# A macaron block with NF4 feed-forwards: four places of its order of work are rewritten

## The chip, the core and the metric

The kernel runs on one core of a Trainium2 chip. The metric is the device time of one launch in microseconds: the median of three runs. The core has five engines with a queue of instructions each: TensorE (PE, matrix products and transposes), VectorE (DVE), ScalarE (ACT), GpSimd (POOL) and SyncE (SP), which here issues all DMAs. An engine walks its queue in order; semaphores make it wait for the others.

## The reference

x is [1, 1024, 512] in float32. The block is "macaron": half a feed-forward, attention, half a feed-forward, each on a layer norm of its input and added to it. Both feed-forwards use the same weights, given as 4-bit NF4 codes with one scale for each 64 weights.

```python
def _L0_ffn_ref(x, gate_q, gate_absmax, up_q, up_absmax, down_q, down_absmax):
    Wg = dequant_nf4(gate_q, gate_absmax, (M, HD))      # M 1792, HD 512
    Wu = dequant_nf4(up_q, up_absmax, (M, HD))
    Wd = dequant_nf4(down_q, down_absmax, (HD, M))
    h = silu(x @ Wg.T) * (x @ Wu.T)
    return h @ Wd.T

def _L0_attn_ref(x, qkv_w, qkv_b, out_w, out_b):        # 32 heads of 16
    q, k, v = split(x @ qkv_w + qkv_b)
    q, k = rope(q), rope(k)
    scores = q @ k.T / 4 + (1 - causal) * -66504.0
    return softmax(scores) @ v @ out_w + out_b

x = x + 0.5 * _L0_ffn_ref(layernorm(x), ...)
x = x + _L0_attn_ref(layernorm(x), ...)
x = x + 0.5 * _L0_ffn_ref(layernorm(x), ...)
```

## The kernel before

Rows of x are taken in 8 tiles of 128 (xn, xturn and xsplit norm them, transpose them on PE and split them). Every float32 product is made of three products of a high and a low half (fp32r), which is why matmul lines come in threes (L1262 to L1264 for gate and up, L1280 to L1282 for down).

The hidden size is 14 tiles of 128. The weights come in 21 units: 14 hold one hidden tile of gate and up, 7 hold two tiles of down. A unit is made once, in the first feed-forward, in this way: SP loads its codes; POOL shifts them (L631, t_code); ACT evaluates seven "lines" of them (L772 for A1 and B1, into PSUM banks; L777 for A2, A3, B2, B3, B4); DVE merges them (neg, L953 to L964; pos, L970 to L981); POOL scales the sum (sum, L642 and L646, w_scaled); PE transposes it (turn, L1241, always into the same two PSUM banks, so a turn waits for the split of the turn before); ACT takes the high half (L784) and DVE the low half (L986), together called split, into one of three ring buffers wT; SP stores that to HBM (spill, L485, weights_split). SP also brings stored down units back into the ring (bring, L492). The second feed-forward reloads all units from HBM.

A slot m of the first call works on hidden tile m, in two parts of 512 rows of x: gate m 0 and gate m 1 are 24 matmuls for the gate and up of part 0 and part 1 each (items `("gate", m, part, side)`), then silu (ACT, L791) and hid (DVE, L994). The slots 3, 6 and 9 (`AHEAD`) make one unit of down in addition, and that extra unit is turned two slots later, in slots 5, 8 and 11. `FFN_PLAN` is a list of all of this, written out by hand; each engine walks the list and takes what is its own, so a place in the list is a place in up to four queues. SP has its own loop over the units: codes of n+3, spill of n−1, and the brings.

In attention, q and k are computed in QKV (`QKV_PLAN`), split, stored to HBM (L580 and following, qk_rows) and loaded again as stacks: for a group g of 4 heads, `load_stack` (L549, its DMAs are of L556) fills stack_q and stack_k with 12 DMAs of 128 KB, `load_ones` (L561) adds rows of ones. There are three pairs of stack buffers. Of each query row the largest score must be known: 40 maximum tiles for a group (PE L1411 to L1417, then a reduction on DVE, L1107, maxima), negated, turned into rows (max_rows, PE L1428, ACT L867) and sent by SP in four DMAs of 4 KB (`load_max_rows`, L570) into a row of stack_q, half by half (half 0 is query rows 0 to 511). Then a group has 12 steps: scores (PE L1466), exp (ACT L892), the product with v (PE L1481); steps 0 to 3 are of half 0, steps 4 to 11 of half 1. The 40 maximum tiles of group g+1 are laid between the steps of group g; those of group 0 stand in QKV and behind it. `group_plan(g)` writes that list.

## Time and profile before

| | |
|---|---|
| three runs, us | 971.76, 972.5, 975.21 (median 972.5) |
| the profiled execution, us | 974.51 |
| its span, us | 972.8 |
| mean granted clock of TensorE | 0.945 |
| busy: PE, DVE, ACT, POOL | 90%, 58%, 46%, 27% of the span |
| chain that ended last | PE 64%, DVE 14%, ACT 8%, issue 6%, DMA 4%, POOL 2%, SPq 1% |

The page cuts the span into 40 slices of 24.3 us and gives for each the busy tenths of an engine and PE's granted clock (9 is 90% or more):

```profile
PE   1789797899699899879999999999898999999997
DVE  5788888988436686764788888876173111112232
ACT  6778777878424132204566666666612010101210
PEclk9989898989899999865899999999899999999999
```

Roughly the first eleven slices are the first feed-forward, the 18th to 20th the passage into attention, where the clock has its lowest tenths, and the last dozen the second feed-forward. A time is read as follows: the span of a group is only on the path if nothing else ran beside it, so the chain and the waits are read before the sums.

### The profile page before, as it was taken

What the parts mean: (1) busy time and instruction counts of PE and PEld (TensorE: products, weight loads), DVE (VectorE), ACT (ScalarE), POOL (GpSimd) and SP (SyncE); (2) the same over time, 40 slices, a digit from 0 to 9 for tenths busy, and PEclk for the clock granted to TensorE, in tenths of its full rate; (3) what the DMA queues carried; (4) which work ended last, traced back from release to release, by engine and by line L of the source; (5) the groups of instructions that cost most, each with busy time, mean ns of one, the idle gap of its engine ahead of it and who ended that gap; (6) DMA issues with size and microseconds to landing.
All of it is one profiled execution on the core that took longest, in us unless ns stands there. A gap on an engine that the chain in (4) does not pass through costs nothing.

```text
span 972.8 us, 13280 instructions
## 1 busy us (share of the span) xinstructions
PE 874.9 (90%) x4938; PEld 641.7 (66%) x4938; DVE 565.4 (58%) x938; ACT 446.3 (46%) x598; POOL 262.1 (27%) x297
## 2 busy tenths in 40 slices
PE   1789797899699899879999999999898999999997
PEld 0668686677588687545545554554386888888885
DVE  5788888988436686764788888876173111112232
ACT  6778777878424132204566666666612010101210
POOL 4344554446521265501133423122100000000000
PEclk9989898989899999865899999999899999999999
DMA  6243335272438042475044314500021222323555
GB/s 183 87 151 130 131 130 173 87 238 94 167 114 281 15 160 102 137 97 92 9 60 67 52 24 60 68 3 2 1 87 44 87 87 95 122 86 130 177 213 172
DMA packets 38537, 102.51 MB, mean 105 GB/s; under 512 B 12478, under 2 KB 16446, under 8 KB 31294
## 3 DMA queue, kind: packets, MB, share of 16 engines
q1 hardware_dynamic: 38476, 101.69, 35.8%
q8 instruction: 39, 0.64, 0.3%
q14 instruction: 22, 0.18, 0.1%
HBM read 68.63 MB, written 32.65 MB: 104 GB/s over the span
## 4 chain that ended last, share of the span: by engine, by line
PE 64%; DVE 14%; ACT 8%; issue 6%; DMA 4%; POOL 2%; SPq 1%; DVEq 0%; ACTq 0%; POOLq 0%
PE ps L1481 7%; PE ps L1262 6%; PE ps L1264 6%; PE ps L1263 6%; PE ps L1411 6%; PE ps L1280 5%; PE ps L1281 5%; PE ps L1282 5%; PE ps L1466 4%; ACT lines L777 3%; DVE maxima L1107 3%; DMA stack_q<-max_rows 2%; PE ps L1428 2%; DVE ps L953 2%; ACT ps L772 2%
## 5 line engine op out<-in xcount | busy, mean ns | idle before, releaser
L1107 DVE TENSOR_REDUCE maxima<-ps 128x1 f32<-128x512 f32 (+3 forms) x320 | 186.1, 630 | 57.7 <-PE ps L1417 36.6
L892 ACT ACTIVATE probs<-ps 128x1024 f32<-128x1024 f32 (+1 forms) x192 | 148.8, 809 | 109.9 <-PE ps L1466 107.9
L1262 PE MATMUL ps<-xT_hi,wT 128*128 128x512 f32 x448 | 180.4, 403 | 10.6 <-DVE wT L986 7.0
L1264 PE MATMUL ps<-xT_lo,wT 128*128 128x512 f32 x448 | 177.5, 396 | 0.0
L1263 PE MATMUL ps<-xT_hi,wT 128*128 128x512 f32 x448 | 177.5, 396 | 0.0
L1411 PE MATMUL ps<-stack_k,stack_q 48*128 48x512 f32 (+3 forms) x384 | 128.7, 421 | 3.0 <-DVE maxima L1107 1.3
L994 DVE TENSOR_TENSOR hid<-silu_g,ps 128x512 f32<-128x512 f32 (+1 forms) x56 | 38.3, 685 | 144.6 <-PE ps L1264 130.7
L738 POOL TENSOR_SCALAR_AFFINE_SELECT probs<-probs 128x256 f32<-128x256 f32 x128 | 51.9, 407 | 216.2 <-ACT probs L892 213.4
L1466 PE MATMUL ps<-stack_q,stack_k 50*128 50x512 f32 (+3 forms) x384 | 101.2, 427 | 8.2 <-DMA stack_q<-max_rows 6.8
L1262 PEld LDWEIGHTS ps<-xT_hi,wT 128*128 128x128 f32 x448 | 86.6, 193 | 29.2 <-DVE wT L986 7.6
L777 ACT ACTIVATE lines<-t_code 128x1024 f32<-128x1024 bf16 x105 | 105.4, 1048 | 0.4 <-DVE ps L970 0.4
L1411 PEld LDWEIGHTS ps<-stack_k,stack_q 48*128 48x128 f32 x384 | 65.4, 200 | 60.0 <-DVE maxima L1107 46.9
L1264 PEld LDWEIGHTS ps<-xT_lo,wT 128*128 128x128 f32 x448 | 86.0, 192 | 18.4
L1263 PEld LDWEIGHTS ps<-xT_hi,wT 128*128 128x128 f32 x448 | 86.5, 193 | 17.6
L1280 PE MATMUL ps<-wT,hs 128*128 128x512 f32 x224 | 88.9, 397 | 9.7 <-POOL hs L451 7.8
L791 ACT ACTIVATE silu_g<-ps 128x512 f32<-128x512 f32 x56 | 33.1, 591 | 127.5 <-PE ps L1264 127.5
L1281 PE MATMUL ps<-wT,hs 128*128 128x512 f32 x224 | 87.9, 392 | 0.0
L1282 PE MATMUL ps<-wT,hs 128*128 128x512 f32 x224 | 87.7, 392 | 0.0
L1481 PE MATMUL ps<-probs,v_ext 128*32 128x512 f32 (+3 forms) x768 | 85.7, 520 | 1.2 <-POOL probs L738 0.9
L642 POOL TENSOR_TENSOR w_scaled<-lines 128x1024 f32<-128x1024 f32 x21 | 50.3, 2394 | 105.5 <-DVE lines L981 100.9
L1466 PEld LDWEIGHTS ps<-stack_q,stack_k 50*128 50x128 f32 x384 | 53.3, 195 | 35.5 <-ACT probs L892 17.9
L772 ACT ACTIVATE ps<-t_code 128x512 f32<-128x512 bf16 x84 | 48.5, 597 | 49.3 <-DVE lines L964 44.0
(113 smaller groups left out, 1313.0 us busy)
## 6 DMA issues: line engine op xcount, KB each, us to landing
wT<-weights_split SPq DMA_DIRECT2D x35, 1024.0 KB, 4.8
weights_split<-wT SPq DMA_DIRECT2D x21, 1024.0 KB, 4.3
stack_q<-qk_rows SPq DMA_DIRECT2D x42, 128.0 KB
stack_k<-qk_rows SPq DMA_DIRECT2D x42, 128.0 KB
qk_rows<-qk_hi SPq DMA_DIRECT2D x16, 256.0 KB, 2.0
qk_rows<-qk_lo SPq DMA_DIRECT2D x16, 256.0 KB, 2.0
codes<-in_L_ffn_gate_q SPq DMA_DIRECT2D x14, 256.0 KB, 2.8
codes<-in_L_ffn_up_q SPq DMA_DIRECT2D x14, 256.0 KB, 3.0
```

The lines of the kernel that those rows point to most:

```text
L777: act.activation(lines[:, LINE_SLOT[name], :], t_code[:, n % 2, :], ACT.Copy, bias=sign * b, scale=sign * a).then_inc(lines_ready, 1)
L892: act.activation(probs[step % 3][pair][:, :, c:HALF], ps[:, 2 * pair:2 * pair + 2, c:HALF], ACT.Exp, scale=float(D) ** -0.5).then_inc(exp_ ...
L1107: dve.tensor_reduce(maxima[:, c // BANK, st, heads[0]:heads[-1] + 1:2], ps[:, side_bank(item), 0:len(heads) * width].rearrange("p (j n) -> ...
L1262: pe.matmul(bank, w[0], xT_hi[:, kt, cols], start=kt == 0, stop=False)
L1263: pe.matmul(bank, w[1], xT_hi[:, kt, cols], start=False, stop=False)
L1264: ins = pe.matmul(bank, w[0], xT_lo[:, kt, cols], start=False, stop=kt == KT - 1)
L1280: pe.matmul(bank, a[0], w[0], start=first and j == 0, stop=False)
L1281: pe.matmul(bank, a[1], w[0], start=False, stop=False)
L1282: ins = pe.matmul(bank, a[0], w[1], start=False, stop=last and j == 1)
L1411: ins = pe.matmul(ps[:, bank, end - width:end], stack_q[g % 3][rows, a, st * P:(st + 1) * P], stack_k[g % 3][rows, a, c:c + width], start= ...
L1466: ins = pe.matmul(ps[:, 2 * pair + j, c:HALF], stack_k[g % 3][rows, pair, kt * P:(kt + 1) * P], stack_q[g % 3][rows, pair, half * HALF + c ...
L1481: ins = pe.matmul(ps[32 * j:32 * (j + 1), PV_BANK, c:HALF], v_ext[:, kt, GH * g + j, :], probs[step % 3][j // 2][:, j % 2, c:HALF], start= ...
```

## The change

Four places are rewritten; no arithmetic changes.

1. The opening of the first feed-forward. POOL's copy ident_bf16 and its memset of ones move from ahead of the plan to behind rstd 1, and its wait for the first scales from ahead of the plan to ahead of sum 0. Unit 1 has its lines B3 and A1 and its neg ahead of xn 0, and its pos and sum ahead of xturn 4. Slot 0 is written out: silu and hid of part 0, gate 0 1 0, turn 1, split 1, gate 0 1 1.
2. In slots 5, 8 and 11 the turn and split of the extra unit move from ahead of gate m 0 to behind hid m 0, and the first half of gate m 1 stands between them and the turn and split of the next unit.
3. SP issues the brings that belong between two made units after the store of the earlier one, where it issued them one unit before.
4. Attention. The stack buffers have other places, so that stack 1 can be loaded in QKV (ones at qk unit 11, halves at units 12 and 14). The first max_rows of group 0 is sent before SP waits for the last units and before stack 2, and the second one before ones 2, stack 2, out_bias and raw_wo. The last 16 of the 40 maximum tiles of group 0 (`LED`) move from ahead of group 0 into its steps 0 to 2, its second max_rows from step 0 to step 3, and all 40 of group 1 into steps 3 to 11.

The diff, with what is cut marked by "...":

```diff
-        stack_q, stack_k = ([at(f"stack_{x}{n}", kib + 8 * (x == "k"), [P, 2, S], F32R)
-                             for n, kib in enumerate((0, 28, 116))] for x in "qk")
-        wo = [at("wo_hi", 16, [P, KT, E], F32R), at("wo_lo", 132, [P, KT, E], F32R)]
+        stack_q = [at(f"stack_q{n}", kib, [P, 2, S], F32R) for n, kib in enumerate((0, 16, 28))]
+        stack_k = [at(f"stack_k{n}", kib, [P, 2, S], F32R) for n, kib in enumerate((8, 116, 36))]
+        wo = [at("wo_hi", 124, [P, KT, E], F32R), at("wo_lo", 132, [P, KT, E], F32R)]
         xs = [at("xs_hi", 24, [P, 2, KT, P], F32R), at("xs_lo", 140, [P, 2, KT, P], F32R)]
...
 
-        FFN_PLAN = lines_of(0, ("A1", "A2", "A3", "B2", "B3", "B1", "B4")) + lines_of(1, ("A2", "A3", "B2"))
-        FFN_PLAN += [("neg", 0), ("stats", 0), ("rstd", 0), ("pos", 0), ("sum", 0), ("stats", 1), ("rstd", 1)]
+        FFN_PLAN = lines_of(0, ("A1", "A2", "A3", "B2", "B3", "B1", "B4")) + lines_of(1, ("A2", "A3", "B2", "B3", "A1"))
+        FFN_PLAN += [("neg", 0), ("stats", 0), ("rstd", 0), ("pos", 0), ("sum", 0), ("stats", 1), ("rstd", 1), ("neg", 1)]
         FFN_PLAN += [("xn", 0), ("xn", 1), ("xturn", 0), ("xsplit", 0)]
         for st in range(1, HT):
             FFN_PLAN += ([("xn", st + 1)] if st + 1 < HT else []) + [("xturn", st), ("xsplit", st)]
-        FFN_PLAN += lines_of(1, ("A1",)) + [("turn", 0), ("split", 0), ("gate", 0, 0, 0), ("neg", 1)]
-        FFN_PLAN += [("xn", st) for st in range(HT, ST)] + lines_of(1, ("B3", "B4"))
+        FFN_PLAN += [("turn", 0), ("split", 0), ("gate", 0, 0, 0)] + lines_of(1, ("B1",)) + [("xn", HT), ("xn", HT + 1)]
+        FFN_PLAN += lines_of(1, ("B4",)) + [("xn", HT + 2), ("xn", HT + 3), ("pos", 1), ("sum", 1)]
         for st in range(HT, ST):
-            FFN_PLAN += [("xturn", st), ("xsplit", st)] + (lines_of(1, ("B1",)) if st == HT + 1 else [])
-        FFN_PLAN += [("gate", 0, 0, 1), ("pos", 1), ("sum", 1)] + lines_of(2, ("A2", "A3", "A1"))
-        for m in range(MT):
+            FFN_PLAN += [("xturn", st), ("xsplit", st)]
+        FFN_PLAN += [("gate", 0, 0, 1)] + lines_of(2, ("A2", "A3", "A1", "B2"))
+        FFN_PLAN += [("neg", 2), ("silu", 0, 0), ("hid", 0, 0), ("gate", 0, 1, 0), ("turn", 1), ("split", 1), ("gate", 0, 1, 1)]
+        FFN_PLAN += lines_of(2, ("B1", "B3", "B4")) + [("pos", 2), ("sum", 2)] + lines_of(3, ("A2", "A3", "A1"))
+        FFN_PLAN += [("silu", 0, 1), ("hid", 0, 1)]
+        for m in range(1, MT):
             nx = MADE.index(m + 2 if m + 2 < MT else m + 5)
-            made_last = [MT + p for slot, p in AHEAD.items() if slot == m - 2]
-            for unit in made_last:
-                FFN_PLAN += [("turn", MADE.index(unit)), ("split", MADE.index(unit))]
-            if m > 0:
-                FFN_PLAN += [("gate", m, 0, 0), ("gate", m, 0, 1)]
+            FFN_PLAN += [("gate", m, 0, 0), ("gate", m, 0, 1)]
             if m == MT - 1:
                 FFN_PLAN += [("hs", 0), ("hs", 1)]
             FFN_PLAN += [("neg", nx)] + lines_of(nx, ("B2", "B1", "B3", "B4")) + [("pos", nx), ("sum", nx)]
             FFN_PLAN += [("silu", m, 0), ("hid", m, 0)]
+            made_last = [MADE.index(MT + p) for slot, p in AHEAD.items() if slot == m - 2]
+            for n in made_last:
+                FFN_PLAN += [("turn", n), ("split", n), ("gate", m, 1, 0)]
             turned_next = MADE.index(m + 1 if m + 1 < MT else MT + 3)
-            if m == 0:
-                FFN_PLAN += [("gate", m, 1, 0), ("gate", m, 1, 1)]
             FFN_PLAN += [("turn", turned_next), ("split", turned_next)]
-            if m > 0:
-                FFN_PLAN += [("gate", m, 1, 0), ("gate", m, 1, 1)]
+            FFN_PLAN += [("gate", m, 1, part) for part in range(len(made_last), 2)]
             FFN_PLAN += lines_of(nx + 1, ("A2", "A3", "A1")) + [("silu", m, 1)]
             if m in AHEAD:
...
             QKV_PLAN += [("v", 5 + i)] + leading[15 + 3 * i:18 + 3 * i]
-        QKV_PLAN += leading[24:]
+        LED = 24
 
         def group_plan(g):
 
             columns = [HALF - first_col(half, kt) + STEP_COLUMNS for half, kt in PV_STEPS]
             work = [("max", g + 1, n) for n in range(NMAX)] if g + 1 < GROUPS else []
             cost = [len(MAX_TILES[n][3]) * MAX_TILES[n][2] + 64 for n in range(len(work))]
+            late = leading[LED:] if g == 0 else []
+            if late:
+                columns[:HT - 1] = [0] * (HT - 1)
             plan, k = [], 0
             for n in range(NPV):
                 side = []
+                if late and n < HT - 1:
+                    side += late[n * len(late) // (HT - 1):(n + 1) * len(late) // (HT - 1)]
                 while k < len(work) and (sum(cost[:k]) * sum(columns) < sum(cost) * sum(columns[:n + 1])):
                     side.append(work[k])
                     k += 1
                     if k == NMAX_LOW + 3:
                         side.append(("max_rows", g + 1, 0))
-                if n == 0:
+                if n == (0 if g > 0 else HT - 1):
                     side.insert(1, ("max_rows", g, 1))
...
                     spill(n - 1)
-                if n + 1 < UNITS:
-                    for k in range(RING_OF[n] + 1, RING_OF[n + 1]):
+                    for k in range(RING_OF[n - 1] + 1, RING_OF[n]):
                         bring(k)
             spill(UNITS - 1)
...
 
-            def load_stack(g, cols, loaded):
-
-                for jj in range(2):
+            def load_stack(g, cols, loaded, halves=(0, 1)):
+
...
                     load_stack(0, slice(i // 8 * HALF, i // 8 * HALF + HALF), stack_loaded[0] if i > 8 else first_stack_low)
+                if i == 11:
+                    load_ones(1)
+                if i in (12, 14):
+                    load_stack(1, slice(0, S), stack_loaded[1], [i // 2 - 6])
+            load_max_rows(0, 0)
             for i in range(QK_UNITS - 3, QK_UNITS):
                 wait_unit_out(i)
             sp.wait_ge(qk_done, QK_UNITS)
             sp.wait_ge(v_done, ST)
-            load_ones(1)
-            load_stack(1, slice(0, S), stack_loaded[1])
-            load_max_rows(0, 0)
-            load_ones(2)
-            load_stack(2, slice(0, S), stack_loaded[2])
-            sp.dma_start(out_bias[:, :], out_b.rearrange("(a n) -> a n", a=1).broadcast_to([P, E])).then_inc(out_bias_loaded, 16)
-            sp.dma_start(raw_wo[:, :, :], out_w.rearrange("(c p) n -> p c n", p=P)).then_inc(wo_loaded, 16)
             for g in range(GROUPS):
                 load_max_rows(g, 1)
+                if g == 0:
+                    load_ones(2)
+                    load_stack(2, slice(0, S), stack_loaded[2])
+                    sp.dma_start(out_bias[:, :], out_b.rearrange("(a n) -> a n", a=1).broadcast_to([P, E])).then_inc(out_bias_loaded, 16)
+                    sp.dma_start(raw_wo[:, :, :], out_w.rearrange("(c p) n -> p c n", p=P)).then_inc(wo_loaded, 16)
                 if 1 <= g < GROUPS - 2:
                     sp.wait_ge(scored, 2 * NPV * g)
                     load_stack(g + 2, slice(0, S), stack_loaded[(g + 2) % 3])
...
             shift_codes(1)
-            pool.wait_ge(first_loaded, 16 * FIRST_CONSTS)
-            pool.tensor_copy(ident_bf16[:, :], ident[:, :]).then_inc(const_set, 1)
-            pool.memset(ones[:, :, :], 1.0).then_inc(const_set, 1)
             for kind, *at_item in FFN_PLAN:
                 if kind == "rstd":
                     inverse_deviation(at_item[0], 0)
+                    if at_item[0] == 1:
+                        pool.tensor_copy(ident_bf16[:, :], ident[:, :]).then_inc(const_set, 1)
+                        pool.memset(ones[:, :, :], 1.0).then_inc(const_set, 1)
                 if kind == "sum":
                     n = at_item[0]
                     if MADE[n] == MT:
                         pool.wait_ge(consts_loaded, 16 * CONSTS)
+                    if n == 0:
+                        pool.wait_ge(first_loaded, 16 * FIRST_CONSTS)
                     scale_unit(n)
                     if n + 2 < UNITS:
                         shift_codes(n + 2)
```

The change moves instructions, and three places matter most. The first is ACT's queue in slots 4 and 5. The row of L791 is silu, L784 the high half of a split, L772 and L777 are lines; wT_59 is the ring buffer of the extra unit, wT_60 that of the next one. Before:

```order
L772 ACTIVATE ps<-t_code 128x512 [waits merged] x2
L791 ACTIVATE silu_g<-ps 128x512 [waits hid_done,gate_done]
L784 ACTIVATE wT_59<-ps 128x1024 [waits up_done,spilled1,w_turned]
L777 ACTIVATE lines<-t_code 128x1024 [waits merged]
L772 ACTIVATE ps<-t_code 128x512 [waits merged] x2
L777 ACTIVATE lines<-t_code 128x1024 [waits merged] x2
L791 ACTIVATE silu_g<-ps 128x512 [waits hid_done,gate_done]
L784 ACTIVATE wT_60<-ps 128x1024 [waits up_done,spilled2,w_turned]
L777 ACTIVATE lines<-t_code 128x1024 [waits merged,t_ready]
```

After (its L799 is silu, L792 the high half, L780 and L785 the lines):

```order
L780 ACTIVATE ps<-t_code 128x512 [waits merged] x2
L799 ACTIVATE silu_g<-ps 128x512 [waits hid_done,gate_done]
L785 ACTIVATE lines<-t_code 128x1024 [waits merged]
L780 ACTIVATE ps<-t_code 128x512 [waits merged] x2
L785 ACTIVATE lines<-t_code 128x1024 [waits merged] x2
L799 ACTIVATE silu_g<-ps 128x512 [waits hid_done,gate_done]
L792 ACTIVATE wT_59<-ps 128x1024 [waits up_done,spilled1,w_turned]
L792 ACTIVATE wT_60<-ps 128x1024 [waits up_done,spilled2,w_turned]
L785 ACTIVATE lines<-t_code 128x1024 [waits merged,t_ready]
```

The split into wT_59 has moved behind the four lines and the silu of part 0, and stands directly ahead of the split into wT_60.

The second place is PE's queue at the start of group 0: L1411 to L1417 are maximum tiles, L1466 the scores of a step; stack_q_89 and stack_k_92 are the buffers of group 0, stack_q_90 and stack_k_93 those of group 1. Before, the last maximum tile of group 0 (first row), then step 0, whose sides are the first tiles of group 1 and the turn of the second max_rows (L1428):

```order
L1411 MATMUL ps<-stack_k_92,stack_q_89 128x512 [waits side_taken_dve]
L1415 MATMUL ps<-mask_rows,ident_rows 128x128
L1417 MATMUL ps<-mask_rows,ident_rows 128x64
L1466 MATMUL ps<-stack_q_89,stack_k_92 128x512 [waits v_taken,v_padded,qk_biased,max_rows_in0]
L1466 MATMUL ps<-stack_q_89,stack_k_92 128x512
L1411 MATMUL ps<-stack_k_93,stack_q_90 128x128 [waits side_taken_dve,stack_loaded1]
L1415 MATMUL ps<-mask_rows,ident_rows 128x128
L1417 MATMUL ps<-mask_rows,ident_rows 128x64
L1411 MATMUL ps<-stack_k_93,stack_q_90 128x128
L1415 MATMUL ps<-mask_rows,ident_rows 128x128
L1417 MATMUL ps<-mask_rows,ident_rows 128x64
L1428 MATMUL ps<-ident,neg_max 8x128 [waits side_taken_dve,neg_max_ready]
```

After (its L1419 to L1425 are maximum tiles, L1474 scores):

```order
L1419 MATMUL ps<-stack_k_92,stack_q_89 128x256
L1423 MATMUL ps<-mask_rows,ident_rows 128x128
L1425 MATMUL ps<-mask_rows,ident_rows 128x64
L1474 MATMUL ps<-stack_q_89,stack_k_92 128x512 [waits v_taken,v_padded,qk_biased,max_rows_in0]
L1474 MATMUL ps<-stack_q_89,stack_k_92 128x512
L1419 MATMUL ps<-stack_k_92,stack_q_89 128x512 [waits side_taken_dve] x2
L1474 MATMUL ps<-stack_q_89,stack_k_92 128x512 x2
L1419 MATMUL ps<-stack_k_92,stack_q_89 128x512 [waits side_taken_dve] x2
L1419 MATMUL ps<-stack_k_92,stack_q_89 128x384 [waits side_taken_dve]
L1423 MATMUL ps<-mask_rows,ident_rows 128x128
L1425 MATMUL ps<-mask_rows,ident_rows 128x64
L1474 MATMUL ps<-stack_q_89,stack_k_92 128x384 [waits exp_done]
```

Step 0 now stands ahead of sixteen tiles of the same group, and neither group 1's tiles nor a turn of max_rows is in its way.

The third is SP's queue ahead of group 0: L570 sends max_rows (max_rows_86 is half 0), L561 rows of ones, L556 parts of a stack. Before:

```order
L556 DMA stack_k_93<-qk_rows 16x2x1024
L556 DMA stack_q_90<-qk_rows 16x2x1024
L556 DMA stack_k_93<-qk_rows 16x2x1024
L570 DMA stack_q_89<-max_rows_86 2x512 [waits side_taken_act]
L570 DMA stack_q_89<-max_rows_86 2x512 x3
L561 DMA stack_k_94<-one_rows 2x2048 x2
L556 DMA stack_q_91<-qk_rows 16x2x1024
```

After (its L583 and L585 store q and k, L573 sends max_rows, L564 ones, L559 stacks):

```order
L559 DMA stack_q_90<-qk_rows 16x2x1024
L559 DMA stack_k_93<-qk_rows 16x2x1024
L583 DMA qk_rows<-qk_hi_80 128x512 [waits qk_hi_ready]
L585 DMA qk_rows<-qk_lo_83 128x512 [waits qk_lo_ready]
L573 DMA stack_q_89<-max_rows_86 2x512 [waits side_taken_act]
L573 DMA stack_q_89<-max_rows_86 2x512 x3
L573 DMA stack_q_89<-max_rows_87 2x512 [waits qk_lo_out0,qk_hi_out0,qk_done,qk_lo_out2,v_done,qk_hi_out2,side_taken_act,qk_lo_out1,qk_hi_out1]
L573 DMA stack_q_89<-max_rows_87 2x512 x3
L564 DMA stack_k_94<-one_rows 2x2048 x2
```

The twelve loads of stack 1 have left the place ahead of max_rows, and both halves of max_rows now stand ahead of ones 2 and stack 2.

## Rows read from the trace of the kernel before

**Rows 1.** Waits of PE, whole span: engine, line, releaser: us in total, times, longest us.

```profile
PE ps L1241 <- DVE wT L986: 17.2, 3, 5.9
...
PE ps L1280 <- POOL hs L451: 7.8, 1, 7.8
```

**Rows 2.** Timeline, opening: start us, us, engine line op out<-in xcount [idle before <-releaser].

```profile
13.55 0.36 DVE L1009 BATCH_NORM_AGGREGATE moments<-stats 128x2 f32<-128x6 f32 x4
...
17.09 0.20 POOL L661 TENSOR_SCALAR rstd_tmp<-moments 128x4 f32<-128x4 f32 x1
...
20.11 1.52 ACT L812 ACTIVATE first_xn<-xres,shift,rstd 128x512 f32<-128x512 f32 x2 [3.92 <-POOL shift L671]
...
29.92 0.79 PE L1262 MATMUL ps<-xT_hi,wT 128*128 128x512 f32 x1 [2.37 <-DVE wT L986]
...
52.70 0.79 PE L1262 MATMUL ps<-xT_hi,wT 128*128 128x512 f32 x1 [4.58 <-DVE wT L986]
...
54.79 1.29 DVE L953 SCALAR_TENSOR_TENSOR ps<-ps,lines 128x512 f32<-128x512 f32 x2
...
60.23 1.04 PE L1241 MATMUL ps<-ident,w_scaled 128*128 128x128 f32 x8
...
66.83 0.69 DVE L994 TENSOR_TENSOR hid<-silu_g,ps 128x512 f32<-128x512 f32 x1 [2.50 <-PE ps L1264]
```

**Rows 3.** Timeline, slot 5 of the first feed-forward.

```profile
107.58 1.94 PE L1241 MATMUL ps<-ident,w_scaled 128*128 128x128 f32 x8 [5.51 <-DVE wT L986]
...
108.98 0.69 DVE L994 TENSOR_TENSOR hid<-silu_g,ps 128x512 f32<-128x512 f32 x1 [1.54 <-ACT silu_g L791]
...
111.76 1.29 DVE L953 SCALAR_TENSOR_TENSOR ps<-ps,lines 128x512 f32<-128x512 f32 x2
...
118.37 1.02 ACT L784 ACTIVATE wT<-ps 128x1024 fp32r<-128x1024 f32 x1
...
119.48 0.68 DVE L994 TENSOR_TENSOR hid<-silu_g,ps 128x512 f32<-128x512 f32 x1
...
122.21 0.59 ACT L791 ACTIVATE silu_g<-ps 128x512 f32<-128x512 f32 x1
...
123.44 1.29 DVE L953 SCALAR_TENSOR_TENSOR ps<-ps,lines 128x512 f32<-128x512 f32 x2
```

**Rows 4.** Timeline, first down matmuls and the last turns.

```profile
234.65 6.89 SPq L492 DMA_DIRECT2D wT<-weights_split  x2
...
241.59 11.43 SPq L485 DMA_DIRECT2D weights_split<-wT  x2
...
246.48 1.03 PE L1241 MATMUL ps<-ident,w_scaled 128*128 128x128 f32 x8
...
250.39 1.03 ACT L784 ACTIVATE wT<-ps 128x1024 fp32r<-128x1024 f32 x1 [7.93 <-DMA weights_split<-wT]
```

**Rows 5.** The chain that ended last, around group 0: start us, us, what.

```profile
426.62 8.91 DMA stack_q<-max_rows
...
441.42 10.76 DMA stack_q<-max_rows
```

**Rows 6.** Timeline, from QKV into group 0 of attention.

```profile
418.92 11.03 DVE L1107 TENSOR_REDUCE maxima<-ps 128x1 f32<-128x512 f32 x19
...
424.68 2.51 SPq L570 DMA_DIRECT2D stack_q<-max_rows  x4
...
435.57 0.80 PE L1466 MATMUL ps<-stack_q,stack_k 50*128 50x512 f32 x2 [6.38 <-DMA stack_q<-max_rows]
```

**Rows 7.** Windows: stretch, its us, busy us of each engine (instructions), PEclk, DMA share, GB/s.

```profile
452.22:470.60 18.38, 18.38 (x90) 9.51 (x90) 9.30 (x17) 8.45 (x10) 0.00 (x0) 0.52 0.01 2
490.26:512.04 21.78, 20.08 (x176) 10.32 (x173) 18.70 (x33) 14.34 (x18) 7.54 (x12) 1.00 0.36 42
479.58:512.04 32.46, 30.66 (x285) 16.96 (x282) 26.62 (x50) 20.98 (x28) 10.79 (x20) 1.00 0.39 51
```

**Rows 8.** The page's DMA issues: KB each, us from issue to landing.

```profile
qk_rows<-qk_hi SPq DMA_DIRECT2D x16, 256.0 KB, 2.0
```

1 line of the change is left out of this document (added).

## The prediction

> **What bounds the kernel now.** I read the page's share of busy time and its forty slices first. TensorE (PE) is busy 90% of the span and carries 64% of the chain that ended last, VectorE (DVE) 14% and ScalarE (ACT) 8%: most of the kernel runs at PE's pace, and a change can gain only where PE idles or where its clock is down. The waits of PE [rows 1] say where it idles: 17.2 us in three waits of a turn (L1241) for the low half of the turn before it (L986), and 7.8 us in one wait of the first down matmul. Then I read the timelines of the stretches that the change rewrites: the opening [rows 2], one slot with an extra unit [rows 3], the last turns [rows 4] and the passage from QKV into attention, by the chain [rows 5], by the timeline [rows 6] and by windows [rows 7].
>
> Two stretches are not PE's. Slots 3 to 11 of the first feed-forward call are a loop of ACT lines and DVE merges, into which PE's turns are hung; PE waits there. And from about 418 to 452 us, group 0 of attention waits twice for four small transfers of the maxima: the first is issued by 426.62 and lands 8.91 us later, the second takes 10.76 us [rows 5], both behind large loads of the stacks on the same queue.
>
> All sums are made against the profiled execution, 974.5 us (span 972.8). The median of the three runs is 972.5, so 2.0 come off at the end.
>
> **Opening.** POOL's two constant instructions leave its stream ahead of rstd 0. The last moments are ready at 13.55+0.36, and rstd starts at 17.09 [rows 2]; without what stands between, it starts at about 14.0, 3.1 earlier. But ACT now has one line more (A1 of unit 1) ahead of xn 0 and is free at about 18.3, so xn 0 goes from 20.11 to 18.3: −1.8, and the first gate matmul from 29.92 to 28.1. The second part is that unit 1 is merged earlier. Gate 1 0 waits 4.58 at 52.70 for split 1; turn 1 now stands between the parts of gate 0 1 with its unit long ready, so that wait goes and neg 3, which started at 54.79, starts at about 50.2: −4.6. Of the 2.50 us that hid of slot 1 waits at 66.83 for its gate, about 0.9 goes. In all −5.5. Bounds: −1.8 (only the rstd part survives) to −8 (both parts and the wait at 66.83 in full). PE's constants for the mask move back to about 28 us on SP's queue; they are used only in QKV, so I cost that at nothing.
>
> **Turns of the extra units (slots 5, 8 and 11).** Removed: PE's turn ahead of gate m 0, which waits 5.51 at 107.58 and sits cold at 1.94 for eight [rows 3]. Gate m 0 then starts about where the turn did. The hid before the next merge is done at 109.67, and neg could start 2.1 us before its 111.76, since the split_lo in between has moved: −2.1. What is put in the way: turn, split, turn, split now stand in one row between the two parts of the slot. Gate m 0 (24 matmuls from 107.58, as cold at its start as the gate of 52.70, which reaches its turn at 60.23: 7.5 us for a part [rows 2]) puts the extra turn at 115 to 116 and the hid of part 0, now at 119.48 [rows 3], at 117.4 to 118.0. Its split_lo follows to 119.2, the next turn (same PSUM banks, so after that split_lo) ends at 120.4. ACT then does the next unit's split_hi at 120.4 where it did it at 118.37: behind it queue the lines A2, A3 and A1, silu of part 1 (122.21, now 118.37+2.03+3.84=124.25) and, by the 1.23 from silu to the next neg (122.21 to 123.44), neg at about 125.5 instead of 123.44. So each of the three slots becomes 2.0 longer: +6.0. Gain and loss fall on the same ACT/DVE loop, and PE's own saved idle buys nothing there. Bounds: −6.3 if the second split is hidden (three times −2.1), +9 if the second ACT split costs its full 1.02, twice, and the merge behind it waits too.
>
> **Stores.** SP issues two brings from 234.65 (6.89 us, the second held until its ring buffer is free) before it stores unit 17 from 241.59. Split 18 waits for that store until 250.39, 7.93 of ACT idle [rows 4], while its turn ended at 246.48+1.03=247.5. With the store first, split runs at about 247.6: −2.8. Nothing further behind is late for this: the brings wait for the same buffers as before. Bounds 0 to −2.9.
>
> **Attention.** Stack 1 (twelve DMAs and two rows of ones) is loaded within QKV, since its buffers no longer overlap with ones in use. Its price there: the stores of qk_hi stand on the same queue, and 2.0 us to landing is their median [rows 8]; QKV is PE-bound, and three rotating buffers cover a delay of that kind: nothing. The first max_rows is sent only from 424.68 [rows 6], behind twelve loads; now it goes out right behind the last store, at about 413. Group 0 then no longer waits for it until 435.57, but starts when PE gets there. Sixteen of the forty maximum tiles of group 0 (VectorE, 11.03/19=0.58 each [rows 6]) move out of the way, into steps 0 to 2. Start about 420.0. Steps 0 to 2 are bound by those sixteen reductions: 9.3 plus 1.0, to 430.5. Then come the negation (0.6), the turn of the second half (1.4), ACT's copy (0.6), four sends (2.5, as 424.68 has them) and 2.0 for landing: step 4, which needs them, starts at about 438 instead of 452.22. PE meets a wait of about 3.5 us there that did not stand there before; that is the price of the lead. Steps 4 to 11 of group 0 took 479.58−452.22=27.4 with 27 tiles, part of it cold: from 452.22 to 470.60 the granted clock was 0.52, at PE busy 18.38 of 18.38 us. The same steps of group 1 at 1.00 took 21.78 [rows 7]. Ten more tiles stand in them now (37 instead of 27), at 0.65 each +6.5: 28.3 hot, so group 1 starts at 438+28.3=466.3, −13.3; with the 27.4−21.8=5.6 of cold clock it starts at 471.9, −7.7. I take the middle, −10.5, since the wait ahead is far shorter (3.5 against 10.8) but of the same kind.
>
> The Trainium skill (TensorE: Matmul & The Clock Gate, "Part 1: The HAM clock gate") says that "the default state is throttled, and activity releases the throttle". The row of 452.22 speaks against taking that at face value here: PE was busy throughout those 18.38 us and stayed at 0.52, close to the lower of its two levels (1.2 GHz against 2.4). By the page the clock would come back at once behind so short a wait, and the attention term would be −13.3, the first rival below; by the row it is −7.7.
>
> **Sum.** −5.5+6.0−2.8−10.5=−12.8. 974.5−12.8=961.7 for the profiled execution, 959.7 for the median: 960. The likeliest case's own range is 953 to 966 (opening ±2, turns ±3, attention ±2.8).
>
> **Rivals.**
> (a) The clock is whole again as soon as group 0 resumes: attention −13.3, total −15.6, 957. For it: the stall is a third of the old one; against it, the 18.38 busy us at 0.52 [rows 7]. By the same Trainium skill section this is the case to expect. Chance 0.17.
> (b) The moved turns cost nothing: the second split falls into time in which ACT waits anyway (turns 0 instead of +6.0): 954; with their gain of −6.3 it is 947.5. For it: PE's waits of 17.2 us for L986 [rows 1] are the largest that this change can empty; against it: the two splits stand in front of ACT's lines, and ACT and DVE carry this stage, not PE. Chance 0.13.
> (c) The small transfers stay late. The first max_rows is issued at about 413, but behind a half of stack 1; if it lands as late as the old one did, 8.91 after its issue [rows 5], group 0 starts at 421.9, +1.9, and with the cold clock (−7.7 instead of −10.5, +2.8) and a second landing a few us late the total is 967 to 970. Chance 0.10.
> (d) Slower. The new stall falls in the middle of group 0 instead of ahead of it; if PE's clock drops there and stays at 1.2 GHz through the steps of group 1, those 32.46 us [rows 7], whose DVE is already 26.62 busy, take 32.46×1.44=46.7 (the 18.4 cold us above cost 5.6, so the same work is 12.8 hot: 1.44), +14.3, and steps 4 to 11 of group 0 another +9.7. That makes 984. A cold us costs 5.6/18.4=0.30, so from 960 it takes 58 cold us more to pass 977.4, and this mechanism has some 70; before, the clock returned after 18.4. Chance 0.05.
>
> **How the numbers follow.** Forecast 0.55, (a) 0.17, (b) 0.13, (c) 0.10, (d) 0.05. A measurement of this kernel tells about 0.5% from no change, 4.9 us: below 967.6 is faster, above 977.4 slower. Forecast, (a), (b) and a third of (c) are faster: 0.88; the rest of (c) is the same: 0.07; (d) is slower: 0.05. The range, 951 to 968, leaves out the gain end of (b), part of (c), and (d).
>
> **What would show it.** Right: rstd at about 14.0, xn 0 at 18.3, neg 3 near 50.2; in slots 5, 8, 11 two splits back to back on ACT and neg nx+1 about 2 us later than the neg before it allows, so that slot 5's merge and the next, 11.7 us apart before (111.76 and 123.44), stand about 15.8 apart (109.67 to 125.45); split 18 within 0.3 of its turn; group 0 starting at 420 and group 1 between 466 and 472, with an idle gap of 3 to 4 us on PE before step 4. The term most likely wrong is the turns, since it rests on the order within one slot, with the cold clock inside it; next the attention start, if PE arrives at group 0 later than 420. What makes the whole wrong is a new wait of more than 5 us anywhere between 60 and 235, or a low granted clock past 480.

## The result, and the profile after

Over twenty runs the changed kernel takes 963.9 us in the median (961.16 to 975.18). The kernel before takes 980.25 on the same chips (970.12 to 1000.84); the three runs shown ahead of the prediction, 972.5 in the median, were near its fast end. The comparison leaves out runs more than 1.5% above the fastest of their kernel, and gives a ratio of 0.9926, 95% interval 0.9899 to 0.9953: faster by 0.74%, 7.2 us of 972.5; the interval leaves room for 4.6 to 9.8 us. The prediction was 960 and 12.5 us faster: the sign and the range (951 to 968) held, the gain was forecast 5 us too large.

The profiled execution of the changed kernel took 969.47 us (span 967.5), so its span is only 5.3 shorter than before. Its page, slices of PE and of the granted clock, and the chain by engine:

```profile
PE   1899797889799899899999999999898999999997
...
PEclk9999898989899999966999996999899999999999
...
PE 66%; DVE 14%; ACT 10%; issue 6%; POOL 2%; DMA 1%; SPq 0%; DVEq 0%; ACTq 0%; POOLq 0%
```

In the 18th slice PE has risen from 7 to 9 tenths, and DMA has fallen from 4% to 1% of the chain. There is a new dip of the clock at the 25th slice (about 581 to 605 us), which the kernel before does not have in its trace.

**The opening** (timeline of the changed kernel; answers to [rows 2]):

```profile
14.05 0.20 POOL L667 TENSOR_SCALAR rstd_tmp<-moments 128x4 f32<-128x4 f32 x1 [2.14 <-DVE moments L1017]
...
18.39 1.50 ACT L820 ACTIVATE first_xn<-xres,shift,rstd 128x512 f32<-128x512 f32 x2
...
51.65 1.29 DVE L961 SCALAR_TENSOR_TENSOR ps<-ps,lines 128x512 f32<-128x512 f32 x2
```

rstd at 14.05 (forecast 14.0), xn 0 at 18.39 (18.3), neg 3 at 51.65 (50.2). The merge four units later (neg 7), where the stage has settled, starts at 93.71, 4.2 us earlier than before (97.90).

**Slot 5** (timeline; answers to [rows 3]; L1249 is the turn, L792 the high and L994 the low half of a split, L1002 hid, L961 neg):

```profile
103.30 0.79 PE L1270 MATMUL ps<-xT_hi,wT 128*128 128x512 f32 x1 [5.72 <-DVE wT L994]
...
105.40 1.29 DVE L961 SCALAR_TENSOR_TENSOR ps<-ps,lines 128x512 f32<-128x512 f32 x2
...
111.78 1.03 PE L1249 MATMUL ps<-ident,w_scaled 128*128 128x128 f32 x8
...
112.85 1.03 ACT L792 ACTIVATE wT<-ps 128x1024 fp32r<-128x1024 f32 x1 [0.73 <-PE ps L1249]
...
113.91 1.22 DVE L994 TENSOR_TENSOR wT<-ps,wT 128x1024 fp32r<-128x1024 f32 x1
...
116.46 1.03 ACT L792 ACTIVATE wT<-ps 128x1024 fp32r<-128x1024 f32 x1 [2.59 <-PE ps L1249]
...
120.94 0.69 DVE L1002 TENSOR_TENSOR hid<-silu_g,ps 128x512 f32<-128x512 f32 x1 [2.19 <-ACT silu_g L799]
...
121.54 1.29 DVE L961 SCALAR_TENSOR_TENSOR ps<-ps,lines 128x512 f32<-128x512 f32 x2
```

Two things are to be seen. PE waits 5.72 here as it waited 5.51 before: the turn and the gate behind it wait for the same split, the turn for its PSUM banks and the gate for its weights, so without the turn the gate takes the wait over. And the two splits stand in a row on ACT with 2.59 of idle between them. From this slot's neg to the next it is 16.1 us (forecast 15.8) where it was 11.7: 2.2 won ahead of it, 4.5 lost behind. Over slots 5, 8 and 11 the merges fall behind by 2.3, 2.0 and 2.1, 6.4 in all (forecast 6.0).

**Stores** (timeline; answers to [rows 4]):

```profile
243.36 0.32 SPq L496 DMA_DIRECT2D wT<-weights_split  x1
...
249.69 1.03 ACT L792 ACTIVATE wT<-ps 128x1024 fp32r<-128x1024 f32 x1 [5.05 <-PE ps L1249]
```

The split now follows its turn (248.62 plus 1.03) at once, no DMA releases it, and the merge behind it (neg 20) has gained 2.9 us (forecast 2.8).

**Attention** (waits of PE, then the timeline of PE at steps 0 and 4 of group 0; answers to [rows 1] and [rows 5, 6]):

```profile
PE ps L1270 <- DVE wT L994: 21.9, 7, 6.6
...
PE ps L1436 <- DVE maxima L1115: 10.9, 7, 3.8
PE ps L1288 <- POOL hs L455: 5.0, 1, 5.0
```

```profile
416.74 0.50 PE L1474 MATMUL ps<-stack_q,stack_k 50*128 50x512 f32 x2
...
437.92 0.79 PE L1474 MATMUL ps<-stack_q,stack_k 50*128 50x512 f32 x2 [0.73 <-DMA stack_q<-max_rows]
```

The wait for hs, which the first down matmul had for 7.8 us, is 5.0 long; the waits for the maxima, 10.9 in seven, are as long as before. Group 0 starts at 416.74 (forecast 420.0) and its step 4 at 437.92 (438). PE waits 0.73 there, not 3.5: it is slow enough on the way, at half clock. Group 1 starts at 467.5 where it started at 479.58: 12.1 us earlier, in the upper part of the forecast of 7.7 to 13.3. Yet the end is only 5.3 earlier. The windows say where it goes (us, busy us of each engine, PEclk, DMA share, GB/s):

```profile
420.00:452.00 32.00, 30.38 (x169) 16.39 (x167) 17.94 (x37) 10.57 (x15) 2.55 (x7) 0.52 0.45 55
452.00:470.00 18.00, 16.94 (x144) 8.59 (x143) 15.16 (x29) 9.26 (x13) 3.62 (x9) 1.00 0.21 70
581.00:598.00 17.00, 17.00 (x86) 8.33 (x88) 9.56 (x18) 6.79 (x7) 0.00 (x0) 0.51 0.16 18
```

From 581 to 598 us, in group 4, the clock is at half and PE busy for all 17.00 us; ahead of it the groups stand 11.7 us earlier than before, behind it 5.0. The spell takes 6.65 us, and the order of work within group 4 is that of the kernel before.

### The profile page after: what moved, and what is told of

The parts are those of the page before. It is cut to its first block, busy times and chain, and to the rows that moved or that the text cites. A ratio compares the mean times of both kernels' runs of the same rounds, so it can differ in the third digit from the quotient of the medians.

```text
span 967.5 us, 13281 instructions
## 1 busy us (share of the span) xinstructions
PE 879.3 (91%) x4938; PEld 642.0 (66%) x4938; DVE 564.5 (58%) x938; ACT 446.7 (46%) x598; POOL 262.5 (27%) x297
## 4 chain that ended last, share of the span: by engine, by line
PE 66%; DVE 14%; ACT 10%; issue 6%; POOL 2%; DMA 1%; SPq 0%; DVEq 0%; ACTq 0%; POOLq 0%
PE ps L1489 7%; PE ps L1419 7%; PE ps L1270 7%; PE ps L1271 6%; PE ps L1272 6%; ACT lines L785 5%; PE ps L1288 5%; PE ps L1290 5%; PE ps L1289 5%; PE ps L1474 4%; DVE maxima L1115 4%; ACT ps L780 2%; DVE ps L961 2%; PE ps L1436 2%; DVE lines L972 1%
## 5 line engine op out<-in xcount | busy, mean ns | idle before, releaser
L1270 PE MATMUL ps<-xT_hi,wT 128*128 128x512 f32 x448 | 182.7, 408 | 25.5 <-DVE wT L994 21.9
L1271 PE MATMUL ps<-xT_hi,wT 128*128 128x512 f32 x448 | 179.5, 401 | 0.0
L1419 PE MATMUL ps<-stack_k,stack_q 48*128 48x512 f32 (+3 forms) x384 | 128.6, 423 | 2.7 <-DVE maxima L1115 1.1
L1002 DVE TENSOR_TENSOR hid<-silu_g,ps 128x512 f32<-128x512 f32 (+1 forms) x56 | 38.3, 685 | 145.5 <-PE ps L1272 126.6
L1419 PEld LDWEIGHTS ps<-stack_k,stack_q 48*128 48x128 f32 x384 | 65.5, 200 | 63.9 <-DVE maxima L1115 51.9
L785 ACT ACTIVATE lines<-t_code 128x1024 f32<-128x1024 bf16 x105 | 105.4, 1048 | 0.5 <-DVE ps L978 0.4
L1474 PE MATMUL ps<-stack_q,stack_k 50*128 50x512 f32 (+3 forms) x384 | 103.2, 429 | 2.0 <-ACT probs L900 1.3
L799 ACT ACTIVATE silu_g<-ps 128x512 f32<-128x512 f32 x56 | 33.1, 591 | 127.5 <-PE ps L1272 127.5
L648 POOL TENSOR_TENSOR w_scaled<-lines 128x1024 f32<-128x1024 f32 x21 | 50.2, 2391 | 107.5 <-DVE lines L989 102.9
L1474 PEld LDWEIGHTS ps<-stack_q,stack_k 50*128 50x128 f32 x384 | 54.1, 197 | 27.2 <-ACT probs L900 17.4
L780 ACT ACTIVATE ps<-t_code 128x512 f32<-128x512 bf16 x84 | 48.3, 596 | 42.7 <-DVE lines L972 39.3
```

The costliest lines, as they stand in the source:

```text
L785: act.activation(lines[:, LINE_SLOT[name], :], t_code[:, n % 2, :], ACT.Copy, bias=sign * b, scale=sign * a).then_inc(lines_ready, 1)
L1270: pe.matmul(bank, w[0], xT_hi[:, kt, cols], start=kt == 0, stop=False)
L1271: pe.matmul(bank, w[1], xT_hi[:, kt, cols], start=False, stop=False)
L1419: ins = pe.matmul(ps[:, bank, end - width:end], stack_q[g % 3][rows, a, st * P:(st + 1) * P], stack_k[g % 3][rows, a, c:c + width], start= ...
L1474: ins = pe.matmul(ps[:, 2 * pair + j, c:HALF], stack_k[g % 3][rows, pair, kt * P:(kt + 1) * P], stack_q[g % 3][rows, pair, half * HALF + c ...
```

## The experiments

All kernels were compared with the kernel before on the same chip. For the attention part one number is read from each trace: the time from the POOL rstd of the norm ahead of attention (292.95 in the trace of before), called the anchor here, to the first of the four sends of the second max_rows of group 1 (482.26 there). The expectations call it "the last rstd of the first norm".

### e1 to e4: each part alone

Each is the kernel before with the hunks of one part of the diff (shortened here); where opening and turns share a list, slot 0 is written out for itself, so that the loop over m starts at 1:

```diff
 e1: + opening list, slot 0, POOL constants behind rstd 1      e2: + turn, split of the extra unit behind hid m 0
-        FFN_PLAN += lines_of(1, ("A1",)) + [("turn", 0), ...        -            for unit in made_last: turn, split
+        FFN_PLAN += [("neg", 2), ("silu", 0, 0), ("hid", 0, 0), ("gate", 0, 1, 0), ("turn", 1), ("split", 1), ...
 e3: - for k in range(RING_OF[n] + 1, RING_OF[n + 1])          + for k in range(RING_OF[n - 1] + 1, RING_OF[n])
 e4: + stack_q/stack_k/wo places, LED, group_plan(0), order of load_stack and load_max_rows
```

> The kernel before with the new opening alone (slot 0 with its turn 1, unit 1 earlier, POOL's constants behind rstd 1). Theory (the four parts add, each with the size read from the two traces): the merge neg 7 starts 4.2 us earlier than in the kernel before (97.9 to about 93.7) and the end follows by about 4 us: ratio 0.996. Rival (the lead of the opening is used up later by the waits of the slot loop or by the down stage): neg 7 earlier by 4.2, but the first down matmul of the fourth hs (261.7) unchanged, ratio 1.000.

> The kernel before with the moved turns alone (slots 5, 8 and 11). Theory: each of the three slots becomes 2.0 to 2.3 us longer (three steps of the neg behind it), neg 17 is 6.4 us later, and the whole kernel about 6 us slower: ratio 1.006. Rival (the moved turns only cost because the opening had shifted the slots; alone they save PE's wait): neg 17 unchanged or up to 6 us earlier, ratio 1.000 or 0.994.

> The kernel before with the brings issued behind the store alone. Theory: split 18 no longer waits 7.9 us for the store of unit 17 and neg 20 starts 2.9 us earlier (253.8 to about 250.9): ratio 0.997. Rival (the wait for hs behind it takes the place): the down matmuls behind 261.7 are not earlier, ratio 1.000.

> The kernel before with the attention part alone. Theory: step 4 of group 0 starts 14 us earlier (452.2 to about 438) and group 1 12 us earlier (479.6 to about 467.5), and the kernel 12 us faster: ratio 0.988. Rival (the lead is partly given back by a lower granted clock in the later groups, as in the profile of the changed kernel, where the clock was at half from about 584 to 601 us): group 1 12 us earlier, but the median only 5 to 7 us faster, ratio 0.993 to 0.995.

| kernel | median (lowest to highest), us | runs | ratio (95%) | what the trace shows |
|---|---|---|---|---|
| e1 opening | 971.6 (965.19 to 981.55) | 10 | 0.9947 (0.9889 to 1.0005) | neg 7 5.5 earlier, norm ahead of attention 4.2 earlier |
| e2 turns | 978.98 (975.75 to 992.0) | 10 | 1.0002 (0.9955 to 1.0049) | neg 17 5.7 later from a start 0.3 earlier: 6.0 for three slots; norm 5.95 later |
| e3 stores | 983.49 (969.64 to 993.21) | 4 | none given | neg 19 2.2 later by its start, neg 20 0.6 earlier: 2.9 gained at that place |
| e4 attention | 972.13 (967.47 to 979.74) | 10 | 0.9971 (0.9906 to 1.0036) | anchor to send 178.5 us where the first trace had 189.3 |

In the traces the parts of the first feed-forward do what they were said to, each at the place and with the size forecast, and they add. In the times, ratios of ten runs have intervals of half a per cent to each side, since the kernel before itself ranges from 969.28 to 1009.08 in these rounds. e2 shows the trap: its trace is 6 us late at the end of the first call, where its ratio of 1.0002 shows no loss and its interval leaves out the 1.006 that was expected; its fastest run, 975.75, is 6.5 above the fastest of the kernel before, 969.28. e4's trace has step 4 at 441.47 and group 1 at 469.48 (expected: 438 and 467.5); its ratio misses its theory (0.988) as well, and its interval is too wide to tell its rival from no change. So the argument goes by places in the traces first, and by the ratio second.

The time of a run goes with its mean granted clock: for the kernel before, 968.18 us at 0.957, 983.6 at 0.939, 993.69 at 0.927, 1009.08 at 0.908.

### e5 and e6: the turns back, or in another place

The lines that matter of the two edits:

```diff
 e5 (changed kernel, turns as before)
+            for unit in made_last:
+                FFN_PLAN += [("turn", MADE.index(unit)), ("split", MADE.index(unit))]
             FFN_PLAN += [("gate", m, 0, 0), ("gate", m, 0, 1)]
 e6 (changed kernel, turn within gate m 0, split behind neg)
+            FFN_PLAN += [("gate", m, 0, 0)] + [("turn", MADE.index(unit)) for unit in made_last] + [("gate", m, 0, 1)]
+            FFN_PLAN += [("neg", nx)] + lines_of(nx, ("B2",)) + [("split", MADE.index(unit)) for unit in made_last]
```

> The changed kernel with the turns of slots 5, 8 and 11 back ahead of gate m 0; opening, stores and attention stay as changed. Theory (turns cost 6.4 us): neg 17 starts about 6.4 us earlier than in the changed kernel (214.1 to about 207.7), the kernel is 6 us faster than the changed one, ratio to the kernel before 0.982 to 0.986. Rival (the down stage is bound by something else and swallows it): neg 17 earlier, end of the first feed-forward not, ratio 0.989 to 0.993.

> The changed kernel, but the extra turn of slots 5, 8 and 11 stands between the two halves of gate m 0 and its split behind the neg of that slot (ACT: behind line B2, DVE: behind neg). If the loop of ACT and DVE is what bounds these slots, neg starts 2.1 us earlier than with the turn ahead of gate m 0 and pays 1.2 for the split_lo within the merge: 0.9 us less for each slot than e5, 2.7 in all, ratio about 0.982. If PE or the ring buffers bound them, no faster than e5 (ratio 0.984 to 0.986).

e5: 956.99 us (956.45 to 959.11, six runs), ratio 0.9819 (0.9773 to 0.9865). neg 17 stands at 208.14 where the changed kernel has 214.09, 5.95 earlier, and the norm ahead of attention 6.7 earlier: the move of the turns cost what its term said, and without it the median is 6.9 us below that of the changed kernel.

e6: 956.56 us (955.88 to 958.66), ratio 0.9814 (0.9768 to 0.9859), the same as e5. Its slot 5, timeline:

```profile
104.83 1.29 DVE L960 SCALAR_TENSOR_TENSOR ps<-ps,lines 128x512 f32<-128x512 f32 x2
...
108.02 1.22 PE L1248 MATMUL ps<-ident,w_scaled 128*128 128x128 f32 x8
...
109.28 1.03 ACT L791 ACTIVATE wT<-ps 128x1024 fp32r<-128x1024 f32 x1 [4.15 <-PE ps L1248]
...
110.34 1.23 DVE L993 TENSOR_TENSOR wT<-ps,wT 128x1024 fp32r<-128x1024 f32 x1 [1.84 <-ACT wT L791]
...
115.07 0.68 DVE L1001 TENSOR_TENSOR hid<-silu_g,ps 128x512 f32<-128x512 f32 x1
...
119.06 1.29 DVE L960 SCALAR_TENSOR_TENSOR ps<-ps,lines 128x512 f32<-128x512 f32 x2
```

neg starts 2.3 earlier than in e5 (104.83 against 107.13) and the next neg 0.13 earlier (119.06 against 119.19). The 0.9 that had been expected for each slot does not come: ACT waits 4.15 for the extra turn and DVE 1.84 for ACT, and so pos starts at 111.48, where e5 has 110.88. What the neg won is gone within the merge.

### e7 and e8: the two halves of the attention part

The lines that matter of the two edits:

```diff
 e7 (e4 without the moved maxima)                    e8 (the kernel before with the moved maxima alone)
+        QKV_PLAN += leading[LED:]                  -        QKV_PLAN += leading[24:]
-            late = leading[LED:] if g == 0 else [] +            late = leading[LED:] if g == 0 else []
+            late = []                              +                if n == (0 if g > 0 else HT - 1):
+                if n == 0:                         (SP's order and the stack buffers as before)
```

> The kernel before with the early stack 1, the moved buffers and the early sends of max_rows, but with all 40 maximum tiles of group 0 ahead of it and its second max_rows in step 0, as before. Theory (the early sends alone carry most of the gain): group 0 starts where PE and DVE are done with the tiles, about 430 instead of 435.6, the second max_rows lands within 2 us, step 4 starts near 442 instead of 452.2, group 1 at about 469.5 to 470, ratio 0.990. Rival (only both together gain): group 1 at 475 or later, ratio 0.995.

> The kernel before with the last 16 maximum tiles of group 0 moved into its steps 0 to 2 and its second max_rows at step 3, but with the loads and sends of SP as before. Theory: the first max_rows still lands at about 435, PE now stands idle for it from about 419 and meets the 16 tiles only behind it; step 4 starts at about 435.6+17=453 or later, group 1 later than 479.6, ratio 1.000 to 1.006. Rival (the moved tiles gain by themselves): group 1 earlier than 477, ratio 0.997 or less.

e8: 984.12 us (979.93 to 995.06), ratio 1.0092 (1.0056 to 1.0128), slower by more than the 1.000 to 1.006 that was expected: without the lead the moved maxima lose. PE's waits from 410 to 480 us, in the longest of its runs:

```profile
PE ps L1471 <- DMA stack_q<-max_rows: 17.8, 2, 17.1
```

PE stands for 17.1 us in front of group 0, where before it did the 16 tiles and then stood for 6.4. Step 4 starts at 457.81 and group 1 at 485.88 (expected: 453 or later, and later than 479.6).

e7: 967.25 us (966.62 to 969.68), ratio 0.9927 (0.9893 to 0.9961). Group 0 starts at 428.22 and its step 4 at 442.46, as its theory said (430, 442), and group 1 at 463.19, 6 us ahead of it. From the anchor to the send it takes 173.2 us, 5.3 less than e4, and group 0 is at half clock for 18 us, not 32. But all ten runs have a mean clock of 0.949 to 0.951, and the trace shows a stretch at half clock that goes with it (windows):

```profile
422.00:440.00 18.00, 17.23 (x99) 10.51 (x99) 12.55 (x26) 4.16 (x6) 1.64 (x4) 0.53 0.18 31
440.00:476.00 36.00, 34.10 (x315) 18.63 (x312) 29.92 (x56) 24.39 (x34) 9.77 (x22) 1.00 0.59 95
476.00:498.00 22.00, 21.62 (x114) 10.97 (x114) 12.27 (x23) 8.79 (x11) 2.76 (x4) 0.53 0.26 31
```

A second spell from 476 to 498 takes back 8.1 us: group 1 takes 40.6 us where the groups behind it take 32.4. The two runs do not part the early load of stack 1 from the earlier sends. Lead and moved maxima together were therefore not better in group 0 than the lead alone, which the prediction had not thought of: it put all of the step's gain on both.

### e9 and e10: both kernels again

> The kernel before, unchanged, for a second trace. Theory (the cold spell around group 0 has another length in each execution, and the first trace of the kernel before had a long one, 422 to 470 us): up to 407 us within 1 us of the first trace, then group 1 starts 4 to 7 us earlier than 479.6, or not, with the granted clock below 1 for 25 to 48 us. Rival (the two waits for the maxima fix the length): group 1 again at 479.6 within 1 us.

> The changed kernel, unchanged, for a second trace. Theory (the spell of half clock from 581 to 598 us came by chance): group 1 within 3 us of 467.5, no spell between 480 and 680, span about 961. Rival: the same spell in the same group, span 967.

e9 (kernel before, no edit): 970.48 us, span 968.8. Up to 424.8 it is within 0.5 us of the first trace, and then the send of group 1 comes at 477.47, where the first had 482.26: 4.8 earlier. The first of each pair of windows is alike; the second is not. Kernel before, first trace:

```profile
422.00:448.00 26.00, 19.45 (x105) 11.74 (x109) 13.85 (x28) 4.99 (x7) 1.72 (x5) 0.50 1.04 136
448.00:470.00 22.00, 21.55 (x111) 10.66 (x109) 10.98 (x21) 8.85 (x12) 1.54 (x4) 0.50 0.08 30
```

Kernel before, second trace:

```profile
422.00:448.00 26.00, 18.93 (x110) 11.10 (x109) 13.82 (x28) 5.01 (x7) 1.74 (x5) 0.54 1.04 130
448.00:470.00 22.00, 18.42 (x147) 9.59 (x143) 14.82 (x29) 11.97 (x15) 2.10 (x6) 0.92 0.12 39
```

From 448 to 470 the first has 0.50 and 111 matmuls, the second 0.92 and 147. Step 4 and the start of group 1 in the second trace:

```profile
453.09 0.79 PE L1466 MATMUL ps<-stack_q,stack_k 50*128 50x512 f32 x2 [3.41 <-DMA stack_q<-max_rows]
...
474.79 0.50 PE L1466 MATMUL ps<-stack_q,stack_k 50*128 50x512 f32 x2
```

Steps 4 to 11 take 474.79−453.09=21.7 us, where the first trace has 27.4. Same program, same engines, 5 us of difference.

e10 (changed kernel, no edit): 964.85 us, span 963.1. The clock is at half from 422 to 454, as from 420 to 452 in the first; the spell in group 4 is not there:

```profile
581.00:598.00 17.00, 16.83 (x147) 8.58 (x144) 14.19 (x26) 11.34 (x14) 3.35 (x7) 1.00 0.25 31
```

147 matmuls instead of 86 in the same window, and a span 4.4 shorter. Group 1 starts at 469.54, within the 3 us of the theory.

### e11 and e12: is PE's wait for the maxima the cause of the spells?

In each of groups 1 to 7, PE waits up to 1.5 us for the turn of the second max_rows, and the spell at 581 begins behind such a wait (the turn at 578.34 follows 1.53 of idle). The turn was moved by one step:

```diff
-                if n == 0:
+                if n == (1 if g > 0 else 0):
                     side.insert(1, ("max_rows", g, 1))
```

> The kernel before, with the second max_rows of groups 1 to 7 turned in step 1 in place of step 0, so that PE has the scores of step 1 to do while DVE negates the maxima. Theory (the spells of half clock in groups 1 to 7 begin behind PE's wait of 1.5 us for that turn): the wait goes, each group becomes up to 1.5 us shorter, about 9 us in all, and the spells within groups 1 to 7 with it, so that the runs lie closer together than the 969 to 1009 of the kernel before; ratio 0.985 to 0.99. Rival 1 (DVE bounds a group, and the wait only moves): a group keeps its 32.3 us, ratio 1.000. Rival 2 (the spells have another cause): wait gone, spread of the runs unchanged. The data may come later for step 4, which then waits for them: ratio over 1.000.

> e6 (the changed kernel with the extra turn between the halves of gate m 0) with the second max_rows of groups 1 to 7 turned in step 1. Theory: as for the kernel before, the wait of 1.5 us in seven groups goes, about 9 us less than e6 (956.6), 947 to 949, ratio 0.972 to 0.975. Rival (DVE bounds a group): as e6, 956 to 957.

e11: 978.53 us (970.86 to 981.6), ratio 1.0013 (0.9975 to 1.005). e12: 970.07 (961.81 to 972.17), ratio 0.9928 (0.989 to 0.9965), 13.5 us slower than e6. PE's waits of e12, and two windows:

```profile
PE ps L1435 <- DVE maxima L1114: 5.6, 5, 1.5
```

```profile
474.00:490.00 16.00, 15.58 (x83) 8.22 (x84) 9.21 (x17) 6.78 (x9) 2.68 (x3) 0.57 0.62 71
512.00:528.00 16.00, 15.89 (x88) 8.39 (x92) 9.13 (x17) 6.71 (x9) 2.31 (x3) 0.57 0.58 69
```

The wait is still 1.5 us long, in e11 too: at step 1 it is again DVE that is behind. There are two spells in the trace of e11 and three in that of e12 (the two windows, and one from 581 to 592); the trace of e6, with the same waits, has none. So the wait did not go, the median gained nothing, and whether the wait causes the spells stays open: this edit failed to take it away. One part of the theory is not refuted: the ten runs of e11 lie between 970.86 and 981.6, those of the kernel before in the same rounds between 968.67 and 1005.91.

### e13 and e14: e6 with fewer moved maxima

```diff
 e13 (e6 with the attention part of e7)      e14 (e6 with 8 moved tiles in place of 16)
+        QKV_PLAN += leading[LED:]          -        LED = 24
+            late = []                      +        LED = 32
+                if n == 0:                 +        QKV_PLAN += leading[24:LED]
```

> e6 with all 40 maximum tiles of group 0 ahead of it again and its second max_rows in step 0 (the attention part is then the lead of stack 1 and of the sends alone). Theory (the moved tiles cost about 6 us in group 0, since PE stays at half clock from about 414 to 448 us there, and gain nothing): the send of the second max_rows of group 1 comes about 173 us behind the last rstd of the first norm, where e6 has 179.2, and the kernel takes 951 us, unless a spell of half clock of 8 us follows in group 1, as it did in e7: then 958. Rival (the gain of e7 in group 0 was that trace's luck): 179 again, 956 to 957.

> e6 with 8 in place of 16 maximum tiles moved into steps 0 to 2 of group 0. Theory: half of the way, 176 us behind the last rstd of the first norm, 953 to 954. Rival (the length of the spell of half clock in group 0 goes in steps and not with the number of tiles): 173 or 179, one of the two, 951 or 957.

e13: 951.22 us (948.63 to 952.18), ratio 0.9784 (0.9739 to 0.9828): the fastest kernel here, 12.7 us below the changed one and 5.3 below e6, as its theory said (951). By the ratios it is 0.3% below e6, 2.9 us, with intervals that overlap, so the places in the traces have to carry this. From anchor to send 172.6 us. Windows of e6, then of e13, at the start of group 0 and behind:

```profile
414.00:448.00 34.00, 32.23 (x181) 17.21 (x185) 19.75 (x40) 11.72 (x16) 2.84 (x7) 0.55 0.45 66
448.00:466.00 18.00, 16.93 (x150) 8.85 (x142) 14.73 (x29) 9.10 (x13) 3.61 (x9) 1.00 0.12 43
```

```profile
416.00:434.00 18.00, 17.18 (x96) 10.49 (x96) 12.16 (x25) 4.28 (x6) 1.64 (x4) 0.53 0.21 34
434.00:460.00 26.00, 25.25 (x227) 13.64 (x226) 21.29 (x41) 17.67 (x24) 5.28 (x13) 1.00 0.52 92
```

Steps 4 to 11 of group 0, first row to second, of e6 and then of e13:

```profile
432.87 0.80 PE L1473 MATMUL ps<-stack_q,stack_k 50*128 50x512 f32 x2 [0.73 <-DMA stack_q<-max_rows]
...
462.61 0.50 PE L1473 MATMUL ps<-stack_q,stack_k 50*128 50x512 f32 x2
```

```profile
436.34 0.50 PE L1474 MATMUL ps<-stack_q,stack_k 50*128 50x512 f32 x2
...
457.07 0.50 PE L1474 MATMUL ps<-stack_q,stack_k 50*128 50x512 f32 x2
```

Both lose the clock at about the same place; with the tiles moved it is back by 448, with them ahead of the group by 434. The rows do not say what brings it back: PE is busy for nearly all of either stretch.

e14: 965.47 us (963.27 to 969.3), ratio 0.9929 (0.99 to 0.9957). Neither the half way nor one of the two ends: 181.4 us from anchor to send, worse than 16 moved tiles, and a spell at 480 to 500 in addition:

```profile
480.00:500.00 20.00, 20.00 (x111) 9.98 (x111) 11.34 (x21) 9.05 (x10) 1.78 (x4) 0.57 0.21 25
```

Its theory and its rival both missed; the length of the cold stretch is not a smooth function of the number of tiles.

## Why the prediction was right or wrong

| term | forecast | measured |
|---|---|---|
| opening | −5.5 | −5.5 (e1), −4.2 and −4.6 (changed kernel), −4.6 (e5), −4.8 (e6) at neg 7 |
| turns | +6.0 | +6.4 and +6.1 (changed kernel, both traces), +6.0 (e2), −5.95 when undone (e5) |
| stores | −2.8 | −2.9 and −1.3 (changed kernel, both traces), −2.9 (e3) |
| attention, against the first trace | −10.5 | −12.1 |
| attention, middle of all traces | not made | −5.2 |

**Opening, turns, stores.** Mechanism held, and size but for one trace of the stores: in the second trace of the changed kernel the granted clock is 0.50 from 238.3 to 241.7 us, in the down matmuls ahead of the turn, and 1.00 there in the first. The opening's neg 3 came 1.4 later than forecast in the changed kernel and on time in e1 (50.34), which runs the same code in this stretch; e3, whose opening is that of the kernel before, is up to 2.0 later than its first trace there. The turns are the part worth keeping in mind: PE's wait of 17.2 us for L986 [rows 1], the largest in the list that an order of turns could touch, was not emptied but moved to the gate. The gate waited for the same split before, too:

```profile
PE ps L1262 <- DVE wT L986: 7.0, 2, 4.6
```

That makes 17.2+7.0=24.2 us before and 21.9 after. Rival (b) of the prediction, which gave the moved turns nothing or a gain, is refuted by e2 and e5.

**Attention: the step that failed.** The prediction took the 27.4 us of steps 4 to 11, with their 18.38 us at 0.52 [rows 7], as what the kernel before costs, and measured the new start against it. That was one execution. In the other traces of kernels whose group 0 is that of before, these steps take 21.7 (e9), 20.2 (e1), 21.7 (e2), 21.7 (e3) and 23.2 us (e11). From the anchor to the send, four of them have 184.4 (e9), 180.9 (e1), 184.8 (e2) and 184.2 (e3) against its 189.3; with the changed part it is 177.2 and 179.3 (both traces of the changed kernel), 178.5 (e4), 179.2 (e5) and 179.2 (e6). The medians are 184.4 and 179.2: −5.2.

For the changed side the steps were about right: group 0 starts at 416.7 and 418.6 in its two traces (forecast 420.0), step 4 at 437.9 and 439.8 (438), and group 1 at 467.5 and 469.5 (466 to 472). Steps 4 to 11 take 29.6 and 29.8 there; the middle of the forecast was 31.1. The base was over 5 us too high: step 4 comes about 13 us earlier behind the anchor, and 8 of them go again in steps 4 to 11, which the prediction had at 3.7. With −5.2 in place of −10.5 the prediction's own sum is −5.5+6.0−2.8−5.2=−7.5, against −7.2 measured; this is nearer than the interval of 4.6 to 9.8 us can tell.

One reading in that term was wrong as well. It set the coming wait of 3.5 us against 10.8 before, but 10.76 is the time of the transfer [rows 5]. What PE waited at step 4 in that trace was 0.45 us:

```profile
452.22 0.80 PE L1466 MATMUL ps<-stack_q,stack_k 50*128 50x512 f32 x2 [0.45 <-DMA stack_q<-max_rows]
```

In e9 PE waited 3.41 us there, was at half clock from 453.0 to 456.4 and at full clock behind it; the first trace, with its 0.45, stayed at half clock until 470. The longer wait had the shorter cold stretch behind it.

The two profiled executions stand 5.3 us apart for another reason: up to group 1 the changed one is 12.1 ahead, and the spell in group 4 takes 6.65 of it. From neg 20 to the norm it also lost 1.0 us against the trace of before, which no term had; the second trace of the changed kernel did not lose it, and its cause is open. The second traces, which have no such spell, are 5.7 apart (968.8 and 963.1).

In the prediction's opening the bound of −8 is not the sum of the terms named (4.6 and 2.5 make 7.1); nothing rests on it.

**The moved maxima.** The prediction put them into the lead as a gain. e13 takes them back together with what belongs to them (the second max_rows to step 0, the tiles of group 1 to all steps), and is 6.7 us faster than e6 from anchor to send and 5.3 by the medians. The two traces say how: the moved tiles bring step 4 forward by 2.6 us (146.5 against 149.2 behind the anchor), and steps 4 to 11 take 29.7 us with them and 20.7 without. Group 0 is at half clock for about 14 us longer with them. At 0.39 us for each us at half clock (17 us of spell cost 6.65 in group 4) that would be about 5.3 of the 6.7, which is an estimate; that the clock is the cause and not the order itself is not shown. None of this was among the rivals.

**Rival (a), the clock back at once:** refuted; 32 us at 0.52 in group 0 of the changed kernel, 30.38 of them with PE busy. The Trainium skill (TensorE: Matmul & The Clock Gate, "Part 1: The HAM clock gate") has activity release the throttle; these rows do not agree with it in that form, with 21.55 of 22.00 us busy at 0.50 in the first trace of before.

**Rival (c)** did not come: the first max_rows was sent from 408.10 and PE did not wait for it. **Rival (d)**, the clock low through group 1, did not come in group 1, but spells of this kind exist: 6.65 us in group 4 of the changed kernel's first trace, 8.1 in group 1 of e7. A us at half clock cost about 0.4 us in them (6.65 in 17, 8.1 in some 20), more than the 0.30 of the prediction. They may also stand behind the medians of all twenty runs, 980.25 and 963.9, which differ by more (1.7%) than the ratio: ten of the twenty runs of before are above 980 us and none of the changed kernel is above 975.2.

What stays open is what decides the length of such a spell and whether one comes. It is shown that it differs between executions of one program (e9, e10, the first traces); by the mean clock, with one trace of each order, some orders had none in six runs (e5, e6 and e13, 0.955 to 0.965) and one had it in ten of ten (e7, 0.949 to 0.951); it is not shown why.

## What to carry to other kernels

A wait that is the largest in the list of waits may be shared by the instruction behind the one that shows it: before moving work out of its way, ask what the next instruction of that engine waits for. Two splits, or any two instructions of a shared queue, moved side by side cost the queue what stands behind them, so count from the engines that bound the loop. And a term that is measured against one trace's slow stretch needs a second trace of the same kernel: here the second trace was worth 5 of 12 us.

## What the runs showed of the hardware

The same program, twice, was 4.8 us apart within some 50 us around group 0, with the granted clock at 0.50 or at 0.92 from 448 to 470 us, and PE busier by the profile's count in the slower one (21.55 against 18.42 us). The Trainium skill (the same page, Part 1) calls the count of cold matmuls after a start "run-variable"; here the same holds in the middle of a kernel, and the kernel before varied with it, from 966.82 us at a mean clock of 0.957 to 1009.08 at 0.908. At half clock PE can be busy for 17.00 of 17.00 us and do 86 matmuls where it does 147 at full clock: a busy share near 100% with a count of matmuls that has fallen is the sign to look for.
